# A regrouped attention loop, and a float32 output projection in place of the split one

**Trace summary.** One profiled execution on the slowest core, in us unless ns is written; L12 is line 12 of the kernel. 1 busy time (PEld: TensorE's weight loads), 2 busy tenths in 40 slices (PEclk: granted clock), 3 DMA queues, 4 the chain that ended last, 5 costly groups with the idle time before them and its releaser, 6 DMA issues.

```text
span 820.0 us, 18238 instructions
## 1 busy us (share of the span) xinstructions
PE 760.7 (93%) x5674; PEld 572.6 (70%) x5674; DVE 582.7 (71%) x1700; ACT 590.3 (72%) x1854; POOL 471.6 (58%) x397
## 2 busy tenths in 40 slices
PE   5864979999999999999999999999999999998794
PEld 3833946777777777777777777777777777776384
DVE  6751528568787787878787877877888787857362
ACT  3651318879788888887888888797978888886231
POOL 4773524655656566656565757565666566565243
PEclk8575999999999999999999999999999999999897
DMA  8951510000000000000000000000000000000130
GB/s 237 327 179 57 174 50 6 3 7 2 28 2 26 2 26 0 26 1 23 0 23 8 12 6 10 7 11 8 10 9 7 9 1 9 2 9 1 53 91 26
DMA packets 38051, 30.48 MB, mean 37 GB/s; under 512 B 4539, under 2 KB 34958, under 8 KB 37985
## 3 DMA queue, kind: packets, MB, share of 16 engines
q1 hardware_dynamic: 32448, 23.14, 9.8%
q0 software_dynamic: 4096, 5.94, 2.2%
q10 hardware_dynamic: 1440, 0.69, 0.3%
HBM read 15.41 MB, written 18.97 MB: 42 GB/s over the span
## 4 chain that ended last, share of the span: by engine, by line
PE 54%; issue 16%; POOL 16%; DVE 7%; DMA 3%; ACT 2%; ACTq 1%; POOLq 0%; DVEq 0%; SPq 0%
PE SC L1101 10%; PE Z L1123 9%; PE PT L1021 7%; POOL shared L639 7%; PE PJ L1005 4%; POOL zl L625 4%; POOL disp L353 3%; PE Z L1035 3%; PE PJ L1043 2%; PE PJ L1006 2%; PE PJ L1007 2%; PE PJ L1044 2%; PE PJ L1045 2%; ACT shared L721 1%; PE PJ L414 1%
## 5 line engine op out<-in xcount | busy, mean ns | idle before, releaser
L639 POOL TENSOR_TENSOR shared<-shared,rsum 128x1024 f32<-128x1024 f32 x128 | 243.0, 1898 | 232.3 <-DVE rsum L877 190.9
L721 ACT ACTIVATE shared<-SC,nbias 128x256 f32<-128x256 f32 x512 | 236.9, 473 | 0.0
L868 DVE TENSOR_REDUCE nbias<-SC 128x2 f32<-128x512 f32 x256 | 164.4, 683 | 88.9 <-PE SC L1101 88.9
L1021 PE MATMUL PT<-ident,shared 128*128 128x128 f32 x1024 | 148.0, 274 | 2.6 <-POOL shared L639 2.6
L1101 PE MATMUL SC<-QK 64*128 64x256 f32 x1024 | 145.2, 402 | 0.8 <-ACT shared L721 0.8
L1123 PE MATMUL Z<-X 128*64 128x256 f32 x1024 | 138.8, 392 | 0.2 <-ACT zf L736 0.2
L1021 PEld LDWEIGHTS PT<-ident,shared 128*128 128x128 f32 x1024 | 117.3, 142 | 3.7 <-POOL shared L639 3.7
L721 ACT ACTIVATION_READ_ACCUMULATOR shared<-SC,nbias 128x1 f32 x512 | 105.7, 206 | 0.0
L716 ACT ACTIVATE QK<-PJ 128x512 f32<-128x512 f32 x128 | 76.5, 598 | 39.7 <-PE PJ L1007 39.7
L1101 PEld LDWEIGHTS SC<-QK 64*128 64x128 f32 x1024 | 88.2, 186 | 23.3 <-issue 1.3
L625 POOL TENSOR_TENSOR zl<-zf,zh 128x256 fp32r<-128x256 f32 x128 | 93.5, 731 | 6.8 <-ACT zf L736 6.7
(11 more groups left out here) (175 smaller groups left out, 1557.7 us busy)
## 6 DMA issues: line engine op xcount, KB each, us to landing
disp<-empty SPq DMA_DIRECT2D x8, 516.0 KB, 6.8
wqk<-disp SPq DMA_DIRECT2D x12, 258.0 KB, 2.9
X<-in_x_dram SPq DMA_DIRECT2D x4, 512.0 KB, 6.9
ewo<-in_wo_dram SPq DMA_DIRECT2D x8, 256.0 KB, 8.3
x_dram<-shared SPq DMA_DIRECT2D x4, 512.0 KB, 7.4
X<-in_wi_dram SPq DMA_DIRECT2D x8, 256.0 KB, 5.6
shared<-x_dram SPq DMA_DIRECT2D x16, 128.0 KB, 2.1
out_dram<-r_row SPq DMA_DIRECT2D x16, 128.0 KB, 1.8
```

The lines of the kernel that those rows point to most:

```text
L639: nc.gpsimd.tensor_tensor(v, v, bc(rsum[q][:], SEQ), ALU.mult).then_inc(prob_ready, 1)
L721: ins = nc.scalar.activation(prob[p % 4][:, h, c, :], SC[p % 2][h][:, c * SEQ:(c + 1) * SEQ], ACT.Exp, bias=nbias[p % 4][:, k:k + 1], accu ...
L868: nc.vector.tensor_reduce(nbias[p % 4][:, 2 * h:2 * h + 2], SC[p % 2][h][:].rearrange("p (c k) -> p c k", c=2), AX.X, ALU.max, negate=True ...
L1021: ins = nc.tensor.transpose(PT[h][:, j * SEQ + c * P:j * SEQ + (c + 1) * P], prob[tp % 4][:, h, c, j * P:(j + 1) * P], ident[:])
```

**Old kernel.**

| | before |
|---|---|
| median of 3 runs | 822.39 us (821.21 to 824.9) |
| the profiled execution | 822.5 us, span 820.0 us |
| TensorE matmul busy | 760.7 us (93%), 5674 instructions |
| VectorE busy | 582.7 us (71%), 1700 instructions |
| ScalarE busy | 590.3 us (72%), 1854 instructions |
| GpSimd busy | 471.6 us (58%), 397 instructions |
| GpSimd, low part of Z (L625) | 93.5 us, 128 instructions |
| ScalarE, the two copies of Z (L735, L736) | 49.3 us and 48.5 us, 128 instructions each |

**Task.**

```python
def _L0_attn_ref(x, w_q, w_k, w_v, w_o):
    scale = 1.0 / jnp.sqrt(jnp.asarray(D_K, dtype=jnp.float32))
    q = jnp.einsum('bsd,hdk->bhsk', x, w_q)
    k = jnp.einsum('bsd,hdk->bhsk', x, w_k)
    v = jnp.einsum('bsd,hdk->bhsk', x, w_v)
    scores = jnp.einsum('bhqk,bhmk->bhqm', q, k) * scale
    weights = jax.nn.softmax(scores, axis=-1)
    z = jnp.einsum('bhqm,bhmk->bhqk', weights, v)
    b, h, s, dk = z.shape
    z = jnp.transpose(z, (0, 2, 1, 3)).reshape(b, s, h * dk)
    z = jnp.einsum('bse,ed->bsd', z, w_o)
    return x + z
...
x = x + 0.5 * _L0_ffn_ref(_layernorm(x, axis=-1), ...)
x = x + _L0_attn_ref(_layernorm(x, axis=-1), L0_attn_w_q, L0_attn_w_k, L0_attn_w_v, L0_attn_w_o)
x = x + 0.5 * _L0_ffn_ref(_layernorm(x, axis=-1), ...)
```

**Modification.** Q, K, V and the experts keep their split products. The output projection becomes one float32 product for each pair of heads, of the unsplit weights and one unsplit copy of Z. The loop now takes two pairs to a step: scores of both pairs, Z of both pairs two steps back, Q and K of one pair, transposes, V of the step into the first bank of the scores, one or two middle items in another bank of the scores, Q and K of the other pair, and the other transposes. Half of the Q and K copies move from ScalarE to VectorE, the low part of Z is no longer formed, the mean and variance come from an aggregating instruction, and the routing of the second expert block is placed elsewhere in the loop. The core of the diff:

```diff
--- before.py
+++ after.py
-        woh = sb("woh", [P, NPAIR, D], F32R)
-        wol = sb("wol", [P, NPAIR, D], F32R)
...
-        zh = sb("zh", [P, NPAIR, SEQ], F32R)
-        zl = sb("zl", [P, NPAIR, SEQ], F32R)
-        zf = [sb(f"zf{i}", [P, SEQ]) for i in range(2)]
+        zT = sb("zT", [P, NPAIR, SEQ])
...
+        def route_var(dve, f, i):
+            r, s, n = rt[f], R[f], rt[f].n
+            mv, vars_ = r("mv", i), r("vars", i)
+            for j in range(n):
+                ins = nc.vector.bn_aggr(mv[:, j, :], r("st", i)[:, j, :])
+            ins.then_inc(s["stats"], 1)
+            dve.wait_ge(s["stats"], i + 1)
+            nc.vector.tensor_scalar(vars_[:, 0:n], mv[:, :, 1], EPS, None, ALU.add).then_inc(s["vare"], 1)
+            dve.wait_ge(s["vare"], i + 1)
+            nc.vector.scalar_tensor_tensor(vars_[:, n:2 * n], vars_[:, 0:n], EPS, mv[:, :, 1], ALU.mult,
                                            ALU.add).then_inc(s["var_ready"], 1)
...
-        VPS = Z[:, SEQ:2 * SEQ]
-        HALF = PJ[:, 0:SEQ]
-        MIDDLE = {0: ("logit", -2), 2: ("rank", -2), 3: ("o", -1), 4: ("o_back", -1), 5: ("yT", 1), 7: ("tT", -1)}
-
-        PJ_READ = {"g": (qk_ready, NPAIR), "rank": (R[1]["rank_read"], 1), "o": (oT_ready, 1),
-                   "o_back": (o_added, 1), "yT": (yT_lo, 1), "tT": (R[1]["tT_ready"], 1),
-                   "logit": (R[1]["logit_read"], 1)}
-
-
-        O_TAIL = {0: range(5), 1: (5,), 2: (6,), 3: (7,)}
+        VPS = SC[0][0]
+        MB = SC[1][0]
+        HALF = MB[:, 0:SEQ]
+        RIGHT = MB[:, SEQ:2 * SEQ]
+        LOGITS = RIGHT[:, 0:BT * NE].rearrange("p (n e) -> p n e", e=NE)
+        RANKS = RIGHT[:, BT * NE:(2 * BT + 1) * NE].rearrange("p (n e) -> p n e", e=NE)
+        O_LAST = SC[1][1][:, 0:SEQ]
...
+            def normalise(b, p):
+                pool.wait_ge(rsum_ready, at(b, p) + 1)
+                q = p % 4
+                v = prob[q][:].rearrange("p h c k -> p (h c) k")
+                nc.gpsimd.tensor_tensor(v, v, bc(rsum[q][:], SEQ), ALU.mult).then_inc(prob_ready, 1)
             def batch(b, par):
...
+                for s in range(NS):
+                    if valid(b):
+                        normalise(b, 2 * s)
+                    if s == 0 and valid(b - 2):
+                        route_rstd(pool, 1, b - 2)
+                    if valid(b):
+                        normalise(b, 2 * s + 1)
+                    if s == 0 and valid(b + 1):
+                        prep_rstd(b + 1)
...
-            nc.scalar.activation(woh[:], wos, ACT.Copy).then_inc(wo_hi, 1)
...
+            def probT_even(b, p):
+                g = at(b, p)
+                act.wait_ge(pT_ps, 2 * g + 1)
+                if not (isinstance(b, int) and g < 2):
+                    act.wait_ge(z_ps, step_of(b, p // 2))
+                nc.scalar.activation(probT[p % 2][0].rearrange("p j q -> p (j q)"), PT[0][:],
+                                     ACT.Copy).then_inc(pT_even, 1)
+            def copy_z(b, s):
+                act.wait_ge(z_ps, step_of(b, s) + 1)
+                if s == 0 and not is_first(b):
+                    act.wait_ge(o_ps, b)
+                nc.scalar.activation(zT[:, 2 * s:2 * s + 2, :].rearrange("p a q -> p (a q)"), Z[:],
+                                     ACT.Copy).then_inc(z_ready, 1)
+            def copy_logits(b):
+                act.wait_ge(R[1]["logit_ps"], b + 1)
+                nc.scalar.activation(rt[1]("lg", 0)[:], LOGITS, ACT.Copy).then_inc(R[1]["logit_read"], 1)
             def batch(b, par):
...
+                for s in range(NS):
+                    nb, ns = next_step(b, s)
+                    tb, ts = steps_back(b, s, 1)
+                    zb, zs = steps_back(b, s, 2)
+                    if valid(b):
+                        for i in range(2):
+                            for h in range(2):
+                                exps(b, 2 * s + i, h)
+                    if valid(nb):
+                        qk_part(nb, 2 * ns)
+                    if s == 3 and valid(b - 2):
+                        route_exp(1, b - 2)
+                    if valid(tb):
+                        probT_even(tb, 2 * ts)
+                    if valid(b):
+                        act.wait_ge(v_ps, step_of(b, s) + 1)
+                        nc.scalar.activation(V[:, :, s * SEQ:(s + 1) * SEQ],
+                                             VPS[:].rearrange("p (t c) -> p t c", t=BT), ACT.Copy).then_inc(v_ready, 1)
                     if valid(zb):
...
+                        copy_z(zb, zs)
+                    if s == 1 and valid(b - 2):
+                        route_tT(1, b - 2, [RIGHT], SEQ)
+                    if s == 1 and valid(b + 1):
+                        prep_hi(b + 1, 1 - par)
+                    if s == 2 and valid(b - 1):
                         act.wait_ge(o_ps, b)
+                    if s == 2 and valid(b - 2):
+                        copy_logits(b - 2)
+                    if s == 2 and valid(b - 1):
                         nc.scalar.activation(oT.rearrange("p t d -> p (t d)"), o_bank(b), ACT.Copy) \
                             .then_inc(oT_ready, 1)
...
                     if valid(tb):
...
+                        probT_even(tb, 2 * ts + 1)
+                    if s == 1 and valid(b - 2):
+                        residual(1, b - 2, x2)
...
+            def qk_part(b, p):
+                dve.wait_ge(qk_ps, at(b, p) + 1)
+                if not (isinstance(b, int) and at(b, p) < 2):
+                    dve.wait_ge(scores_ps, 2 * at(b, p) - 2)
+                nc.vector.tensor_copy(QK[p % 2][:], PJ[:]).then_inc(qk_ready, 1)
+            def maxima(b, p):
+                for h in range(2):
+                    dve.wait_ge(scores_ps, 2 * at(b, p) + h + 1)
+                    nc.vector.tensor_reduce(
+                        nbias[p % 4][:, 2 * h:2 * h + 2], SC[p % 2][h][:].rearrange("p (c k) -> p c k", c=2),
+                        AX.X, ALU.max, negate=True).then_inc(bias_ready, 1)
+            def inverse_sums(b, p):
+                g = at(b, p)
+                dve.wait_ge(exp_done, 2 * g + 2)
+                if not (isinstance(b, int) and g < 4):
+                    dve.wait_ge(prob_ready, g - 3)
+                nc.vector.reciprocal(rsum[p % 4][:], sums[p % 4][:]).then_inc(rsum_ready, 1)
+            def probT_odd(b, p):
+                g = at(b, p)
+                dve.wait_ge(pT_ps, 2 * g + 2)
+                if not (isinstance(b, int) and g < 2):
+                    dve.wait_ge(z_ps, step_of(b, p // 2))
+                nc.vector.tensor_copy(probT[p % 2][1].rearrange("p j q -> p (j q)"), PT[1][:]).then_inc(pT_odd, 1)
+            def add_attention(b, par):
+                if not is_first(b):
+                    dve.wait_ge(R[1]["x_done"], b)
+                dve.wait_ge(o_back_ps, b + 1)
+                nc.vector.tensor_tensor(x2, HALF.rearrange("p (t d) -> p t d", d=D), x1y[par],
+                                        ALU.add).then_inc(o_added, 1)
             def batch(b, par):
...
+                for s in range(NS):
+                    nb, ns = next_step(b, s)
+                    tb, ts = steps_back(b, s, 1)
                     if valid(b):
...
+                        maxima(b, 2 * s)
+                        maxima(b, 2 * s + 1)
+                        inverse_sums(b, 2 * s)
+                    if s == 0 and valid(b - 2):
+                        route_stats(dve, 1, b - 2, x2)
+                    if s == 0 and valid(b + 1):
+                        prep_stats(b + 1, 1 - par)
+                    if s == 1 and valid(b):
+                        prep_x1y(b, par)
+                    if s == 1 and valid(b + 1):
+                        prep_norm(b + 1, 1 - par)
+                    if s == 3 and valid(b - 2):
+                        route_pick(dve, 1, b - 2)
+                    if s == 0 and valid(b - 2):
+                        dve.wait_ge(R[1]["first"], b - 1)
+                    if valid(b):
+                        inverse_sums(b, 2 * s + 1)
+                    if s == 0 and valid(b - 2):
+                        route_var(dve, 1, b - 2)
+                    if s == 0 and valid(b + 1):
+                        dve.wait_ge(c_stats, b + 2)
+                    if valid(tb):
+                        probT_odd(tb, 2 * ts)
+                    if s == 0 and valid(b + 1):
+                        prep_var(b + 1)
+                    if s == 3 and valid(b - 1):
+                        add_attention(b - 1, 1 - par)
+                    if s == 3 and valid(b - 2):
+                        read_ranks(dve, 1, b - 2, RANKS)
+                    if valid(nb):
+                        qk_part(nb, 2 * ns + 1)
+                    if s == 1 and valid(b + 1):
+                        prep_lo(b + 1, 1 - par)
+                    if valid(tb):
+                        probT_odd(tb, 2 * ts + 1)
+                    if s == 0 and valid(b - 2):
+                        route_norm(dve, 1, b - 2, x2, tokid[:, seq(b - 2)])
```

(152 more changed lines are left out.)

286 lines of the change are left out of this document (51 added, 235 removed).

**After the run.** Slower: a run takes 4.5% more time than it did.

The changed kernel took 859.98 us (median of 4 runs, 854.84 to 863.45) against 822.55 us; the ratio is 1.0447, with a 95% interval of 1.0386 to 1.0507. It is 37 us slower. That is inside the forecast's range of 806 to 862 us, at its upper end, but the loss is nearly three times the 14 us that the forecast of 836 us meant.

A forecast was written before the change was run, and what follows sets the result against it. The prediction took TensorE as the attention loop's bound, busy 39.84 of 40 us. A net 0.7 to 2.2 us more a sequence, about 16 times, plus 1 to 3 us drain, less about 1 us, gave 836 us, 806 to 862.

The forecast's parts named there:

- a cheaper regrouped loop on TensorE: TensorE's work in the attention loop: without new waits a sequence would be 0.8 us shorter, dearer projection included.
- a dearer projection: Output projection on TensorE: eight float32 products take 3.7 us, 24 split ones 2.9 us; plus 0.8 us a sequence.
- the term of the waits: TensorE within the loop's steps, waiting for exponentials and VectorE: 1.5 to 3 us of new waits a sequence together.
- fewer changes of kind: TensorE in the loop: about 16 fewer switches between kinds of product a sequence, minus 1.6 us.
- the next sequence's input in the second step: Step transposing the next input: TensorE arrives about 7 us in, VectorE's maxima and GpSimd-side normalisation end nearer 9.
- the copies behind eight exponentials in the first step: First step: eight exponentials precede the copy the second transposes need, maxima come late; another 0.5 to 1.5 us.
- The forecast's net of 0.7 to 2.2 us: Attention loop: 0.7 to 2.2 us more for each sequence, new waits set against TensorE's shorter work.
- its drain: The drain, counted outside the per-sequence net: plus 1 to 3 us.
- its saving: Ahead of the first experts: about 1 us saved.

**Why the direction was right and the size wrong.**

The kernel went from 822.6 to 860.0 us where 836 was forecast. The forecast said: a cheaper regrouped loop on TensorE, a dearer projection, and new waits that outweigh the gain. The step that failed is the term of the waits: 1.5 to 3 us a sequence, where TensorE's idle time grew by 4.3 us a sequence, and with nothing in it for the jump of the loop and for the lower clock behind a wait.

**The main cause.** The changed kernel is 37 us slower because TensorE stands idle for 4.5 us in each sequence, against 0.2 before, and because its clock falls behind the longer waits. Two parts of this lie on VectorE: its order of work, and its pause at the jump back of the loop. Two changes show it. With the next input's normalisation moved ahead of GpSimd's division, and the x+y term out of its way, the kernel took 837.4 us instead of 860.0. With the loop written out besides, it took 814.8 us. That is 22.6 and 22.5 us, together more than the whole loss, with the regrouping and the float32 projection left in place. TensorE still stands idle for 2.2 us in a sequence then, and its smaller work makes up for that. The first of the two moves two pieces of work at once, and what each is worth by itself was not tried. Nor was the loop written out by itself, in either kernel.

**TensorE's own work: right sign, gain too small.** The prediction put the work of a sequence 0.8 us below before (1.6 us for fewer changes of kind, less 0.8 us for the projection). In two sequences of 41.0 us, in which the clock did not fall, the changed kernel's TensorE is busy for 36.9 us; before, it was busy for 39.6 of 39.8 us. That is minus 2.7 us; the average of twelve sequences, with the low clock taken off, gives minus 2.8. The projection, put alone into the old loop, made a sequence 0.17 us longer and the kernel 2.3 us slower (824.4 against 822.1), not 0.8 us a sequence. Its price had been taken from the duration of a run of products, which holds the tail of the last; between starts the eight cost 3.4 us. So the regrouping gave nearly 3 us and not 1.6; no run tells which part of it gave the rest.

**The waits: the step that failed.** The prediction gave 1.5 to 3 us of new waits a sequence. TensorE's idle time is 4.1 us in one sequence of a pass and 4.9 to 5.3 in the other. The prediction named two of the places. One is the next sequence's input in the second step (1.93 us). The other is the copies behind eight exponentials in the first step (1.44 us); it named the copy of the transposed weights there, and TensorE waited for the one of Q and K just ahead of it. The pick in the fourth step (0.72 us) was left out, and so was the jump below. The order of work was read from the diff with durations of the old schedule, and these depend on the neighbour: the normalisation took 1131 ns an operation before and 342 ns in the changed kernel, behind GpSimd's division, while the x+y term beside the division took 1132 ns and, moved away from it, 338 ns. The Trainium skill, "SBUF — State Buffer", in "SBUF: two separate sides", says that VectorE and GpSimd share a port pair, and that of a GpSimd operation and a VectorE operation that is in a two-port mode or has two SBUF inputs, the one that starts first holds the pair for its whole instruction and the other is blocked. The trace agrees, with 1132 ns beside the division and 338 ns away from it; it does not show the mode.

**The jump back: not in the prediction.** Between the end of a pass of the loop and its start VectorE stood idle for 2.9 us with its input ready. Before, its pause at the start of a sequence, behind a jump or not, ended with the scores, 2.0 to 2.3 us after its last work, and no row of the waits shows it idle for nothing. Two sequences in a row:

```profile
433.31 0.69 DVE L868 TENSOR_REDUCE nbias<-SC 128x2 f32<-128x512 f32 x1 [2.31 <-PE SC L1101]
...
472.82 1.29 DVE L868 TENSOR_REDUCE nbias<-SC 128x2 f32<-128x512 f32 x2 [2.03 <-PE SC L1101]
```

The changed kernel put 14 routing instructions at the very end of the pass, so VectorE comes to the jump when the scores are there already, and the whole pause counts: TensorE waits 1.48 and 2.25 us in that step. With the loop written out the idle time was gone, and the two kinds of sequence, 39.7 and 43.0 or more us, became 39.3 to 39.4 us each. The Trainium skill, "Runtime: NRT & Kernel Launch", in "Instruction fetch mechanics", says that a taken branch breaks the sequential prefetch and, where its target is not among the instructions at hand, stalls on a fetch of it. The written-out kernel agrees in that the 2.9 us vanished, though no row here shows the fetch itself.

**The clock: not in the prediction.** Behind a 2-us stretch in which TensorE was busy for 0.63 us, and behind another with 0.33 us, the granted clock fell to about half, the 1.2 GHz level, for some 3 us; over the loop the falls add up to an estimated 18.8 us. Two sequences with the same three waits (1.93, 1.44 and 0.72 us) and no fall took 41.0 us, as between these two starts; four with a fall took 42.6, as between the starts at 474.61 and 517.22 us:

```profile
648.79 0.51 PE L1112 MATMUL SC<-gateT,r_tokT 128*128 128x8 f32 x4
...
689.80 0.51 PE L1112 MATMUL SC<-gateT,r_tokT 128*128 128x8 f32 x4
```

So one fall behind these waits costs 1.6 us. No run changes the clock alone. The kernel with the loop written out, where no wait of TensorE from 300 to 700 us is longer than 1.1 us, kept 0.97 or more throughout the loop. The Trainium skill, "TensorE: Matmul & The Clock Gate", in "HAM oscillation — how this bites in real kernels", describes a loop whose waits throttle the clock again and again; the trace agrees, with nine falls in the loop.

**The sum.** Averaged over twelve sequences: minus 2.8 us of work, plus 4.3 us of idle time, plus 1.6 us of clock, makes plus 3.1, which is what was measured (37.6 us over twelve). The forecast's net of 0.7 to 2.2 us came from two errors that partly cancelled: too small a gain in work, and too small a sum of waits with no clock in it. Taken sixteen times with its drain and its saving, that net gives 834 to 860 us, 847 in the middle; the 836 us stood at the low end of its own sum, and no reason was given for that. That the measured time still lies within 806 to 862 us is in part the luck of the cancelled errors. Outside the twelve sequences, with four more sequences, the drain and the stretch ahead of the experts in it, the two profiled executions differ by 4.0 us.

**What did not help.** Moving the routing instructions from the end of a sequence behind the next maxima took the first step's wait from 16.2 to 1.3 us in 400 us, but the kernel took 884.8 us: GpSimd's scatter, which stands ahead of its divisions, then started later, and the second step's wait grew from 12.2 to 27.4 us. In the written-out kernel, copying Q and K between the exponentials cut its wait by 10 us in 400 and cost 8 us in all. So a wait's length in the table is not what its removal gives.

**What to carry to other kernels.**

When a regrouping puts several stages into one bank or one in-order step, each engine's order becomes a chain: add up where each engine will be when TensorE arrives, with the neighbour's port and the loop's jump in it, before counting fewer instructions as a gain. Where VectorE's work is slowed by GpSimd's, place it ahead of the instruction that wakes GpSimd. Let no engine that TensorE waits for reach the jump late, with its next input already there, or write the loop out. Count a long wait on TensorE with the half clock that can follow it.

**What was not expected of the hardware.**

- VectorE lost 2.9 to 3.1 us at a jump back in the loop; written out, the same program lost nothing ahead of the maxima there.
- Eight float32 products of 128x128 by 256 columns (16 records) took 3.35 us from first start to the next operation, against 2.93 us for the 24 fp32r products of the split form. In place, in the old loop, the change cost 0.17 us a sequence, and it took 93.5 us of work off GpSimd and a copy of about 49 us off ScalarE.
- Of six waits of 1.93 or 1.94 us in the changed kernel, four were followed by about 3 us at half clock and two were not; the sequences took 42.6 and 41.0 us.
